# Gates and experts of a gated cross-attention block on 128-token tiles that cross batch elements

### What is the reference?

```python
def xattn(encoder_hc, decoder_hq, w_sim, b_sim, W_qv, b_qv):
    Sim = (encoder_hc @ w1)[:, :, None] + (decoder_hq @ w2)[:, None, :] + jnp.einsum('bid,bjd->bij', encoder_hc * w3, decoder_hq) + b_sim[0]
    A = jax.nn.softmax(Sim, axis=2)
    hq_hat = jnp.einsum('bij,bjd->bid', A, decoder_hq)
    Batt = jax.nn.softmax(jnp.max(Sim, axis=2), axis=1)
    hc_bar = jnp.einsum('bi,bid->bd', Batt, encoder_hc)[:, None, :]
    hc_hat = jnp.broadcast_to(hc_bar, encoder_hc.shape)
    feats = jnp.concatenate([encoder_hc, hq_hat, encoder_hc * hq_hat, encoder_hc * hc_hat], axis=-1)
    return feats @ W_qv + b_qv

def ffn(x, Wg, We):                                  # 8 experts of 256x256, top 2
    gate = jax.nn.softmax(jnp.einsum('btd,de->bte', x, Wg), axis=-1)
    top_val, top_idx = jax.lax.top_k(gate, 2)
    top_w = top_val / (jnp.sum(top_val, axis=-1, keepdims=True) + 1e-09)
    x_experts = jnp.einsum('btd,edm->btem', x, We)
    x_sel = jnp.take_along_axis(x_experts, top_idx[..., None], axis=2)
    return jnp.sum(x_sel * top_w[..., None], axis=2)

x = x + jnp.tanh(g_xattn[0]) * xattn(_layernorm(x), ctx_1024, w_sim, b_sim, W_qv, b_qv)
x = x + jnp.tanh(g_ffn[0]) * ffn(_layernorm(x), Wg, We)
```

### Which lines change?

Gates and experts no longer work on one element's 112 tokens, but on 28 tiles of 128 consecutive tokens of all 3584 (28 x 128 = 32 x 112). A DMA from SBUF to SBUF (`repack`) lays each element's x2 rows into the tiles; a tile's norm, transpose and gate logits go in the step two after that of its last element, and its gate weights are worked out for two tiles at a time. Expert units are dealt out to later steps, three or four in a step, at four places in TensorE's order; they begin in step 4, and those left over go in steps 32 to 34. The gate logits are 8 columns wide instead of 112. The mean of e under the second softmax is a product on TensorE with one column instead of a broadcast row and two reductions on VectorE. The attention scaling, the split copies hq_hi and eT_hi and the first norm's scaling move from VectorE to ScalarE. Eight PSUM banks are in use instead of six. The loop is written out in all engines. Of the diff only the main added lines are shown; other waits are left out.

```diff
+    NT = B * L // P
+    assert L <= P and SP * CT == S and SP <= P and NF == 4 * KD and UNITS == 4 and NT * P == B * L
+    assert all((P * t) % L + P <= 2 * L for t in range(NT))
...
+    def last_batch(t):
+        return (P * t + P - 1) // L
+
+
+    def pieces(b):
+        found = []
+        for t in range(b * L // P, (b * L + L - 1) // P + 1):
+            lo, hi = max(b * L, t * P), min(b * L + L, t * P + P)
+            found.append((t, lo - t * P, lo - b * L, hi - lo))
+        return found
...
+    GROUPS = [1, 1] + [2] * 12 + [1, 1]
+    LAST = B + 2
+    STEPS = range(-2, LAST + 1)
+    front = {last_batch(t) + 2: t for t in range(NT)}
+    group_end = {sum(GROUPS[:g + 1]) - 1: g for g in range(len(GROUPS))}
+    group_of = [g for g, n in enumerate(GROUPS) for _ in range(n)]
+    group_start = [sum(GROUPS[:g]) for g in range(len(GROUPS))]
+    units_of = {s: [] for s in STEPS}
+    step = 0
+    for n in range(UNITS * NT):
+        t, u = divmod(n, UNITS)
+        gated = last_batch(group_start[group_of[t]] + GROUPS[group_of[t]] - 1) + 2
+        step = max(step, gated + 1)
+        while len(units_of[step]) >= (4 - step % 2 if step < B else 8 if step < LAST else UNITS * NT):
+            step += 1
+        units_of[step].append((t, u))
+    PLACES = 4
+    group_end_steps = {last_batch(t) + 2: g for t, g in group_end.items()}
+    wexp_splits = {1: (0,), 2: (1,), 3: (2, 3)}
+
+    def units(s, place):
+        share = units_of[s]
+        if len(share) <= PLACES:
+            return share[place:place + 1]
+        cut = [i * len(share) // PLACES for i in range(PLACES + 1)]
+        return share[cut[place]:cut[place + 1]]
...
+    def by_dve(t, u):
+        return u == 0 or t == NT - 1
+
+    def dve_adds(t, u):
+        return 2 * sum(1 for n in range(UNITS * t + u + 1) if by_dve(*divmod(n, UNITS)))
+
+    def act_units(t, u):
+        return sum(1 for n in range(UNITS * t + u + 1) if not by_dve(*divmod(n, UNITS)))
+
+    XR = 4
+    TR = 8
+    HR = 6
...
+            def repack(b):
+                sp.wait_ge(s_x2, b + 1)
+                for t, at, first, n in pieces(b):
+                    if t >= TR:
+                        sp.wait_ge(s_out[t % TR], 16 * (t // TR))
+                    sp.dma_start(xt[t % TR][at:at + n, :], x2[b % XR][first:first + n, :]).then_inc(s_xt[t % TR], 16)
...
+            for s in range(0, LAST + 1):
+                if has(s) and has(s + 2):
+                    sp.wait_ge(s_sim, s + 1)
+                    load_cT(s + 2)
+                if has(s - 1):
+                    repack(s - 1)
+                slot(s, 0)
+                if has(s) and has(s + 4):
+                    sp.wait_ge(s_e, s + 1)
+                    sp.wait_ge(s_xb, s + 1)
+                    load_x(s + 4)
+                if has(s) and has(s + 2):
+                    sp.wait_ge(s_av, s + 1)
+                    load_c(s + 2)
+                slot(s, 1)
+                slot(s, 2)
+                slot(s, 3)
+            store(NT - 1)
...
+            for s in STEPS:
+                t = front.get(s, -1)
+                if has(s):
+                    pe.wait_ge(s_qT, s + 1)
...
+                    for k in range(KD):
+                        mm = pe.matmul(bank_s[0:L, 0:S], qT[:, k, :], cT[s % 2][:, k, :], start=k == 0, stop=k == KD - 1)
                     mm.then_inc(s_sim, 1)
+                if has(s - 1):
+                    b = s - 1
+                    if b == 0:
...
+                    for k in range(KD):
+                        split_product(bank_q[0:L, 0:D], (hq_hi[:, k, :], hq_lo[:, k, :]),
+                                      (wqv_hi[:, k, :], wqv_lo[:, k, :]), k == 0, False)
...
+                    for k in range(KD):
+                        split_product(bank_q[0:L, 0:D], (f_hi[:, k, :], f_lo[:, k, :]),
+                                      (wqv_hi[:, KD + k, :], wqv_lo[:, KD + k, :]), False, False)
+                slot(s, 0)
+                if has(s):
+                    pe.wait_ge(s_a, s + 1)
...
+                    for i in range(CT):
+                        mm = pe.transpose(bank_t[0:SP, i * L:(i + 1) * L], a_norm[:, i * SP:(i + 1) * SP], ident[0:L, 0:L])
+                    mm.then_inc(s_aT_tr, 1)
...
+                    pe.transpose(bank_r[0:1, 0:L], m[:, s:s + 1], ident[0:L, 0:L]).then_inc(s_mT_tr, 1)
+                if has(s - 1):
+                    b = s - 1
...
+                    for k in range(KD):
+                        mm = split_product(bank_q[0:L, 0:D], (eT_hi[b % 2][:, k, :], eT_lo[b % 2][:, k, :]),
+                                           (wp_hi[:, k, :], wp_lo[:, k, :]), False, k == KD - 1)
                     mm.then_inc(s_qv, 1)
+                if has(s):
+                    pe.wait_ge(s_aT, s + 1)
...
+                    for k in range(KD):
+                        for i in range(CT):
+                            mm = pe.matmul(bank_h[:, k * L:(k + 1) * L], c_in[s % 2][:, i, k * P:(k + 1) * P], aT[:, i, :],
+                                           start=i == 0, stop=i == CT - 1)
+                    mm.then_inc(s_av, 1)
+                    pe.wait_ge(s_batt_rinv, s + 1)
+                    pe.matmul(bank_r[0:L, M_COL:M_COL + 1], batt[0:1, :], batt_rinv[0:1, s:s + 1],
+                              start=True, stop=True).then_inc(s_col_mm, 1)
+                if t >= 0:
+                    pe.wait_ge(s_h, t + 1)
...
+                    for k in range(KD):
+                        mm = pe.transpose(bank_t[:, k * P:(k + 1) * P], h[t % 2][:, k * P:(k + 1) * P],
+                                          ident[:, :])
                     mm.then_inc(s_hT_tr, 1)
+                if has(s + 1):
+                    b = s + 1
...
+                    for k in range(KD):
+                        mm = pe.transpose(bank_e[:, k * L:(k + 1) * L], e[b % 3][:, k * P:(k + 1) * P], ident[0:L, 0:L])
                     mm.then_inc(s_eT_tr, 1)
+                slot(s, 1)
+                if has(s):
+                    pe.wait_ge(s_col, s + 1)
+                    for k in range(KD):
+                        mm = pe.matmul(bank_r[:, HC_COL + k:HC_COL + k + 1], e[s % 3][:, k * P:(k + 1) * P],
+                                       batt_col[:, s:s + 1], start=True, stop=True)
+                    mm.then_inc(s_hc_mm, 1)
+                if t >= 0:
+                    pe.wait_ge(s_hT, t + 1)
...
+                    if t == 0:
...
+                    for k in range(KD):
+                        mm = pe.matmul(bank_s[:, 0:E], hT[t % 2][:, k, :], wg[:, k, :], start=k == 0, stop=k == KD - 1)
+                    mm.then_inc(s_lg, 1)
+                slot(s, 2)
+                slot(s, 3)
...
+                    act.activation(a_norm[:, :], a_exp[:, :], ACT.Copy, scale=a_rinv[:, s:s + 1]).then_inc(s_a, 1)
...
+                    act.copy(hq[:, :, :], bank_h[:, 0:KD * L].rearrange("q (k l) -> q k l", k=KD)).then_inc(s_hq, 1)
...
+                    act.copy(batt_col[:, s:s + 1], bank_r[0:L, M_COL:M_COL + 1]).then_inc(s_col, 1)
...
+                    act.copy(hq_hi[:, :, :], bank_h[:, 0:KD * L].rearrange("q (k l) -> q k l", k=KD)).then_inc(s_hq_hi, 1)
...
+                    act.copy(eT_hi[b % 2][:, :, :], bank_e[:, 0:KD * L].rearrange("q (k l) -> q k l", k=KD)).then_inc(s_eT_hi, 1)
...
+                    act.activation(e[b % 3][:, :], x_in[b % 4][:, :], ACT.Identity, scale=rstd1[:, b:b + 1],
+                                   bias=shift1[:, b:b + 1]).then_inc(s_e, 1)
...
+                    act.activation(top_exp[:, 0:GROUPS[g], :], top_d[:, 0:GROUPS[g], :], ACT.Exp).then_inc(s_top_exp, 1)
...
+            def gate_top(g):
+                n, t0 = GROUPS[g], group_start[g]
+                dve.tensor_tensor(top_d[:, 0:n, :], top[:, t0:t0 + n, :], top[:, t0:t0 + n, 0:1].to_broadcast([P, n, 8]),
+                                  ALU.subtract).then_inc(s_top_d, 1)
+                dve.tensor_copy(top_idxf[:, 0:n, :], top_idx[:, t0:t0 + n, 0:2]).then_inc(s_gate, 1)
+                dve.wait_ge(s_gate, GATE * g + 1)
+                dve.tensor_tensor(hot[:, 0:2 * n, :], iota[:, :].unsqueeze(1).to_broadcast([P, 2 * n, E]),
+                                  top_idxf[:, 0:n, :].rearrange("l j k -> l (j k)").unsqueeze(2).to_broadcast([P, 2 * n, E]),
+                                  ALU.is_equal).then_inc(s_gate, 1)
+
+            def gate_weights(g):
+                n, t0 = GROUPS[g], group_start[g]
+                link = GATE * g + 2
+                dve.wait_ge(s_top_exp, g + 1)
+                dve.tensor_reduce(lg_sum[:, 0:n], top_exp[:, 0:n, :], AX.X, ALU.add).then_inc(s_gate, 1)
+                dve.tensor_tensor(top_pair[:, 0:n], top_exp[:, 0:n, 0], top_exp[:, 0:n, 1], ALU.add).then_inc(s_gate, 1)
+                dve.wait_ge(s_gate, link + 2)
+                dve.scalar_tensor_tensor(out=gate_den[:, 0:n], in0=lg_sum[:, 0:n], scalar=EPS_GATE, in1=top_pair[:, 0:n],
```

(117 more changed lines are left out.)

695 lines of the change are left out of this document (343 added, 352 removed).

### What did one profiled run look like?

One profiled execution on the slowest core, in us unless ns is written; L12 is line 12 of the kernel. 1 busy time (PEld: TensorE's weight loads), 2 busy tenths in 40 slices (PEclk: granted clock), 3 DMA queues, 4 the chain that ended last, 5 costly groups with the idle time before them and its releaser, 6 DMA issues.

```text
span 455.2 us, 8982 instructions
## 1 busy us (share of the span) xinstructions
PE 413.2 (91%) x2304; PEld 318.4 (70%) x2304; DVE 380.5 (84%) x1417; ACT 213.0 (47%) x614; POOL 296.8 (65%) x372
## 2 busy tenths in 40 slices
PE   2658999999999999999999999999999999999984
PEld 1446677777777777787777777877777777777762
DVE  1769888988899889988898889888898898888761
ACT  2333444545555445455554444555544454555332
POOL 1346477766666777666667776666667767666666
PEclk9985999999999999999999999999999999999999
DMA  5942112322212222222122222222222222210000
GB/s 148 295 132 63 50 59 76 89 88 88 77 64 72 66 72 87 88 88 87 56 76 62 72 86 88 88 88 58 79 62 74 78 88 88 88 44 12 10 10 22
DMA packets 25883, 35.44 MB, mean 78 GB/s; under 512 B 3216, under 2 KB 21872, under 8 KB 25872
## 3 DMA queue, kind: packets, MB, share of 16 engines
q1 hardware_dynamic: 25872, 35.31, 26.1%
HBM read 31.63 MB, written 3.67 MB: 78 GB/s over the span
## 4 chain that ended last, share of the span: by engine, by line
PE 75%; DVE 7%; POOL 5%; ACT 4%; DMA 3%; issue 3%; SPq 2%; POOLq 0%; DVEq 0%
PE bank_m L296 33%; PE bank_t L296 12%; PE bank_h L386 8%; PE bank_s L332 7%; PE bank_s L375 5%; DMA wexp<-in_L_ffn_We 3%; PE bank_e L367 3%; ACT hT L441 2%; PE bank_h L391 2%; PE bank_e L397 2%; PE bank_t L361 2%; POOL o_pair L671 1%; DVE h L567 1%; DVE wp L633 1%; POOL rstd L679 1%
## 5 line engine op out<-in xcount | busy, mean ns | idle before, releaser
L296 PE MATMUL bank_m<-wexp_hi,hT_hi 128*112 128x512 f32 x256 | 105.4, 412 | 0.0
L296 PE MATMUL bank_m<-wexp_hi,hT_lo 128*112 128x512 f32 x256 | 101.0, 395 | 0.0
L296 PE MATMUL bank_m<-wexp_lo,hT_hi 128*112 128x512 f32 x256 | 100.6, 393 | 0.0
L416 ACT ACTIVATE o_act<-bank_m,w 112x256 f32<-112x256 f32 x192 | 80.5, 472 | 15.8 <-PE bank_m L296 15.8
L661 POOL TENSOR_TENSOR hq_lo<-hqb,hq_hi 128x224 fp32r<-128x224 f32 x32 | 27.0, 845 | 73.2 <-DVE hq_hi L630 73.2
L661 POOL TENSOR_TENSOR f_lo<-f,f_hi 128x224 fp32r<-128x224 f32 x32 | 39.3, 1227 | 31.2 <-DVE f_hi L638 31.2
L296 PEld LDWEIGHTS bank_m<-wexp_lo,hT_hi 128*112 128x112 f32 x256 | 44.8, 175 | 14.9
L332 PE MATMUL bank_s<-cT,qT 128*112 128x375 f32 x128 | 49.8, 514 | 5.2 <-ACT qT L458 5.2
L296 PEld LDWEIGHTS bank_m<-wexp_hi,hT_hi 128*112 128x112 f32 x256 | 44.9, 175 | 9.8 <-issue 0.2
L296 PEld LDWEIGHTS bank_m<-wexp_hi,hT_lo 128*112 128x112 f32 x256 | 44.8, 175 | 9.3
L386 PE MATMUL bank_h<-aT,c_in 125*128 125x112 f32 x384 | 50.7, 284 | 0.5 <-ACT aT L438 0.5
(11 more groups left out here) (100 smaller groups left out, 1034.2 us busy)
## 6 DMA issues: line engine op xcount, KB each, us to landing
cT<-in_ctx_t SPq DMA_DIRECT2D x32, 375.0 KB, 3.1
c_in<-in_ctx SPq DMA_DIRECT2D x32, 375.0 KB
x_in<-in_x SPq DMA_DIRECT2D x32, 112.0 KB, 4.8
out_x<-o_dve SPq DMA_DIRECT2D x32, 112.0 KB, 5.2
wexp<-in_L_ffn_We SPq DMA_DIRECT2D x2, 1024.0 KB, 14.4
wqv<-in_L_xattn_W_qv SPq DMA_DIRECT2D x1, 1024.0 KB, 8.3
w_rows<-in_L_xattn_w_sim SPq DMA_DIRECT2D x1, 112.0 KB, 4.8
bqv_rows<-in_L_xattn_b_qv SPq DMA_DIRECT2D x1, 112.0 KB, 5.0
```

The lines of the kernel that those rows point to most:

```text
L296: mm = pe.matmul(dst, lhs[a], rhs[b], start=first and n == 0, stop=last and n == 2)
L416: ins = act.activation(o_act[p][:, 2 * (u - 1) + j, :], bank_m[u % 2][0:L, j * D:(j + 1) * D], ACT.Copy, scale=w8[p][:, 2 * u + j:2 * u + ...
```

### How long did it take before?

| | before |
|---|---|
| time, median of 3 (lowest to highest) | 457.24 us (456.86 to 457.52) |
| profiled execution, its own time | 457.02 us |
| its span in the profile | 455.2 us |
| TensorE matmul (PE) busy | 413.2 us (91%), 2304 matmuls |
| TensorE weight load (PEld) busy | 318.4 us (70%) |
| VectorE (DVE) busy | 380.5 us (84%) |
| ScalarE (ACT) busy | 213.0 us (47%) |
| GpSimd (POOL) busy | 296.8 us (65%) |
| chain that ended last | PE 75%, DVE 7%, POOL 5%, ACT 4%, DMA 3%, issue 3% |
| mean granted TensorE clock | 0.983 |

### Did it help?

Slower: a run takes 0.99% more time than it did.

The changed kernel took 461.51 us (median of 4, 459.43 to 464.03) against 457.05 us before: 1.0099 times the time before, 95% interval 1.0065 to 1.0133. It is about 1% slower, where 10% faster had been forecast.

A forecast was written before the change was run, and what follows sets the result against it. The prediction took TensorE to bound the middle of the kernel. Its sum was 457 - 23 - 14 - 6 - 4 + 5 = 415 us, less 5 us for a relieved VectorE: 410 us, range 398 to 427 us.

The forecast's parts named there:

- TensorE bounds the middle: Middle of the kernel: TensorE, busy 96.4 of 100 us at full clock, sets the time, VectorE close behind at 89.2.
- Four tiles fewer save 23 us: Expert matmuls on TensorE: 128 rows keep the pace of 112, 5.7 us a tile, so four tiles fewer save 22.8 us.
- The wait of the logits for hT, 14 us, goes: Gate logits on TensorE: an expert unit after the transpose removes the 13.9 us wait for ScalarE's copy of hT.
- Eight columns instead of 112 save 6 us: Four narrow gate-logit matmuls on TensorE: fewer columns save perhaps 0.2 us a step, some 6 us.
- better overlap 4 us: Drains and transposes: they overlap a little better, saving 4 us.
- The hc path costs under 1 us more: Three narrow products of the new hc path: less than 1 us beyond the one they replace.
- Late start and left-over units, 5 us: Expert units: beginning in step 4 instead of 2, with 14 units left for the end, costs 5 us.
- A relieved VectorE is worth 5 us more: VectorE falls well below TensorE; no longer close to the bound, it removes further short stalls, worth 5 us more.
- The way to end slower: Longer chain through ScalarE, repacking and second softmax, in fixed orders: some 2 us wait every step, 465 us; slower 0.05.

### Why was the prediction wrong?

**The measured outcome.** The changed kernel took 461.5 us against 457.1 (1.0099 times, 1.0065 to 1.0133). The main cause is the gate block and its place in VectorE's order. The block works out the gate weights of a pair of tiles in some ten small operations, with a wait for ScalarE's exponential in the middle, and stands ahead of the row maximum of the next step's similarities. In the step looked at, the similarity product ended at 187.57 us and its maximum began at 190.33; TensorE then waited 2.06 us for the scaled attention weights and ran the next 3.4 us at 1.2 GHz. With the block taken out (all tiles use the first tile's gate weights) and all else as it was, the kernel took 441.8 us, 20 us less; with the top-8 search of the gate logits also moved ahead of wp (the weights of the output product's third part, 1.3 us of VectorE), 432.6 us, 29 us less. So the delayed maximum and what it drags along, the lower clock included, ate the gain of the smaller tile count. Taking the block out removes its operations together with its place; moving it alone gave 10 us.

**TensorE bounds the middle: only half right.** It was busy 96.4 of 100 us before and 95.3 after, in the stretch from 200 to 300 us, so it looked bound both times. But over the stretch from 60 to 410 us its busy time fell from 337.7 to 322.9 of 350 us, with 13.7 us at half clock, and of the chain that ended last VectorE has 28% instead of 7%. The fixed order of the other engines decided when its work could start. And in the kernel before a second loop, through VectorE's gate work, was nearly as long (see the wait for hT below).

**Four tiles fewer save 23 us: right.** Twelve expert matmuls on 128 rows start every 0.241 us, against 0.237 on 112 rows; 96 matmuls fewer are 23 us of TensorE's time. It was saved, and spent elsewhere: from step 8 to the start of step 31 the changed kernel has 80 expert units instead of 92, some 17 us less work at 1.4 us a unit, and takes 301.0 us instead of 298.0.

**The wait of the logits for hT, 14 us, goes: the wait went, the gain didn't.** This step failed. In the kernel before, an expert unit put between the transposes of h and the gate logits removes the wait (13.9 to 0.4 us) and makes the kernel slower, 483.6 against 456.7 us. The unit delays the logits by 1.03 us more than the wait did, and behind the logits VectorE's gate work, wp, the product f and, on GpSimd, its low part stand in one chain; the next step's output product waits 27.8 us in all for that. TensorE's wait of 0.43 us a step was not time on sale, as another loop was nearly as long as TensorE's own work. The changed kernel has no such wait for the low part of f; there the gate work stands elsewhere, at the end of the step.

**Eight columns instead of 112 save 6 us, better overlap 4 us: too large.** The four narrow logit matmuls take 0.59 us after 0.65, about 2 us in all. A step with four expert units and no waits takes 12.6 us in the best variant (no gate block, top-8 search first) against 12.96 before, so everything but the tile count is worth 0.36 us a step, some 12 us over 32 steps, and that without the gate block. The forecast had 14 + 6 + 4 us for it.

**The hc path costs under 1 us more: mis-sized.** This is the mean of e under the second softmax, now three narrow products on TensorE. By the distances between starts, the column product takes 0.28 us and the two on e (four matmuls in the trace) 0.37 us a step, where the broadcast row took 0.40: 0.25 us a step, 8 us in all.

**Late start and left-over units, 5 us: right in size.** Up to step 8 the changed kernel has 13 units less, 18 us at 1.4 us each, but is only 10.7 us ahead; from step 31 on it has nine more, 12.6 us, and takes 11.7 us more. By this estimate the term is 7.5 - 0.9 = 6.6 us.

**A relieved VectorE is worth 5 us more: wrong, and this is the step that turned the sign.** Its busy time did fall, from 380.5 to 321.9 us. Less work doesn't help where what is left stands at the wrong place. The old kernel did a tile's gate chain from 8.3 to 10.9 us of each step, behind the softmax of the same step and well ahead of the next one; the new one puts a pair's chain at the end, where the next step's critical operation is next in line. TensorE's waits for a_norm from step 8 on (13.0 us of 22.1) and for the top-8 search, which stands behind wp (11.4 us), are both VectorE's order. The block's operations also grew longer: its last seven would take 1.2 us at their shortest, and took 1.9 on the average, top_pair 1.05 instead of 0.15 us in the step looked at, with GpSimd at work beside it.

**The way to end slower was named: waits of about 2 us in a step from fixed orders.** It had a chance of 0.05, for 465 us. The steps behind a gate block have about that, 14.1 us on the average (steps 9 to 30) against 11.4 to 12.7 in the others. But it blamed the way through ScalarE, the repacking transfer and the second softmax. Fixed orders were right; the block of gate weights was not named, and no wait of TensorE or VectorE is put down to the repacking transfer. The diff showed the order, and the trace of before showed that the row maximum starts 1.46 us into each step; laying one against the other would have given this case far more weight.

**The half clock.** From 60 to 410 us the kernel before had full clock throughout (granted 1.00). The changed kernel dropped in three stretches between 60 and 410 us, each in or right behind a wait of TensorE of 1.9 to 2.1 us, 13.7 us in all. That is worth up to 7 us, half of the stretches, and comes on top of the waits. Over the whole span, start included, it is 16 us against 8 before (granted 0.966 and 0.983). The Trainium skill (TensorE: Matmul & The Clock Gate, Terms) prices a throttled time in this way, at half for half clock; the context products that went from 1.49 to 2.59 us agree roughly.

**What moving without removing does.** With the gate weights moved behind the second norm (h) of the next step the kernel took 451.6 us, 10 us less than the changed kernel; from step 9 on all maxima but one came on time, but waits of 9.0 us for the second softmax came instead. With the top-8 search ahead of wp alone it took 470.5 us, as the row maximum stayed behind the block and the waits for a_norm rose to 34.0 us. With both it took 453.6 us.

**What stays open.** The best variant at 432.6 us is 23 us above the forecast. Steps of 12.6 and 11.2 us, 11.9 on the average, against the 11.3 that the forecast's sum implies ((23 + 14 + 6 + 4 + 5) / 32 = 1.6 us off 12.96) explain some 17 us of it (28 steps of 0.6 us). The rest lies in the first steps and in single waits such as those for f_lo, and wasn't taken apart. How much of the block's 20 us is its wait for ScalarE, how much its own operations, how much GpSimd beside them and how much the clock wasn't tried either. That the kernel without the block also spares the drains their wait for a new tile's gate weights can explain little: TensorE waited for a drain once in the changed kernel, 2.1 us.

### What carries over to other kernels?

When in-order engines hand work round in a loop, look at where each engine's list puts the first operation of the next step's critical chain, and count what stands ahead of it, waits on third engines included; a lower busy share says nothing on that. Grouping small operations for two tiles saves operations but makes one long block, which has to fit into the slack of a single step. Before a wait is entered as a gain, follow what the filler pushes back: filling the 0.43 us wait here bought a 0.9 us wait one step later. One engine that is busy 96% does not rule out a loop through the others that is as long.

### What did the hardware show that was not expected?

In steps 6, 14 and 25 of the changed kernel the lower clock came during or right behind TensorE waits of only 1.9 to 2.1 us; other waits, up to 2.45 us ahead of step 12, brought none. With the gate block taken out, the same wait ahead of step 12 (2.46 us) was followed by 3.4 us at the lower clock, so the length of the wait alone doesn't decide it. By half of the stretch, the 2.06 us wait of step 14 cost up to 1.7 us more, and that of 2.04 us at the end of step 6, with 6.8 us at the lower clock, up to 3.4.

VectorE operations of the same shape became longer, perhaps by what runs beside them. The same product f and its high part took about twice as long on the average after the change, the shapes being equal; first the kernel before, then the changed one (groups by line: busy us, mean ns, idle before):

```profile
L636 DVE TENSOR_TENSOR f<-eT,hqb 128x224 f32<-128x224 f32 x32 | 12.1, 379 | 0.0
L638 DVE CAST f_hi<-f 128x224 fp32r<-128x224 f32 x32 | 8.9, 277 | 1.1
```

```profile
L689 DVE TENSOR_TENSOR f<-eT,hq 128x224 f32<-128x224 f32 x32 | 25.0, 782 | 13.6 <-ACT hq L518 13.5
L693 DVE CAST f_hi<-f 128x224 fp32r<-128x224 f32 x32 | 16.8, 526 | 1.1
```

In the step at 210 us GpSimd is adding up expert outputs during both (timeline of the changed kernel):

```profile
209.94 0.74 POOL L769 TENSOR_TENSOR o_pair<-o_act 128x256 f32<-128x256 f32 x1 [2.76 <-ACT o_act L492]
...
210.12 0.80 DVE L689 TENSOR_TENSOR f<-eT,hq 128x224 f32<-128x224 f32 x1 [0.46 <-ACT hq L518]
...
210.75 0.76 POOL L771 TENSOR_TENSOR o_pair<-o_pair 128x256 f32<-128x256 f32 x1
...
210.95 0.70 DVE L693 CAST f_hi<-f 128x224 fp32r<-128x224 f32 x1
```

The Trainium skill (SBUF — State Buffer, SBUF: two separate sides) says that a VectorE instruction with two SBUF inputs and a GpSimd instruction that reads SBUF contend for a shared port pair, which the first one holds to its end. The lines of f, whose two inputs lie in SBUF, fit that, as do those of top_pair above in step 14 (1.05 instead of 0.15 us); but in two other blocks top_pair took 0.15 us with a GpSimd addition under way, and no run here took GpSimd's work away to prove it. f_hi has one input, and why it grew longer stays open.
